# Whole pairs in the dispatch stage, the low parts ahead of the logits, weights' low parts made earlier, and 143 tiles sent

### Which function is being tuned?

```python
h = tok(x, W)                                   # patches, rfft, one projection: (16, 1024, 64)
h = h + attn(layernorm(h))                      # memory MLP: one AdamW step on its loss's gradient, then read with the new weights
h = h + ffn(layernorm(h))

def ffn(x):                                     # 16 experts, hidden 128, the best two per token
    probs = softmax(x @ gate_w + gate_b)
    top_probs, top_idx = top_k(probs, 2)
    top_probs = top_probs / sum(top_probs)
    return sum over the two picks e of  top_probs[e] * ((silu(x @ w1[e]) * (x @ w2[e])) @ w3[e])
```

### What was edited?

- Stage two takes every pair whole; GpSimd, ScalarE, VectorE and TensorE have one loop body each over all the pairs (the last pair stands alone on some).
- `low()` (rows' low parts) stands ahead of `picks()` and no longer behind `count()`.
- The update's head has no packing copies: TensorE reads `grads` directly, ScalarE makes the decayed parameters, and the matmuls ahead of the first pair stand in another order.
- The weights' low parts `w12l` are made at the end of stage two on VectorE; stage three doesn't wait for them.
- The number of tiles of an expert is rounded up (before: down, and one more); tile 143 of each pass, which can't be in use, is loaded but not sent.

```diff
+LIVE_TILES = (NTOK + NE * 127) // 128
...
-                pair(0, 0)
-                pair(1, 1)
-                with pool.Fori(1, PAIRS // 2 - 1, 1) as two_turns:
+                with pool.Fori(0, PAIRS // 2, 1) as two_turns:
                     for r in range(2):
-                        pair(two_turns * 2 + r, r)
-                pair(PAIRS - 2, 0)
-                pair(PAIRS - 1, 1)
+                        pool.wait_ge(s["ready"], two_turns * 2 + (r + 1))
+                        pool.wait_ge(s["kept"], two_turns * 4 + (r + 1) * 2)
+                        pool.sem_inc(s["go"], 1)
+                        send(r, range(NT2))
...
+                for g in range(G):                                   # ScalarE
+                    r = slice(g * D, (g + 1) * D)
+                    act.activation(par[r, :, 0:D], wkq[r, W0:W0 + 2, r], ACT.Copy, scale=1.0 - LR * WD)
+                act.activation(par[:, :, D:D + 1], bias[:, 0:2].unsqueeze(2), ACT.Copy, scale=1.0 - LR * WD).then_inc(par_in, 1)
...
-                for slot, at in ((1, 0), (2, D), (0, 2 * D)):
-                    dve.tensor_copy(pack[:, at:at + D], grads[:, slot, :])
...
-                        dve.tensor_copy(par[r, l, 0:D], wkq[r, w, r])
...
-                    for c in parts:
+                    for c in range(2):
                         centre(c)
                     normalise()
+                    low()
                     picks()
                     count()
-                    low()
                     label()
                     slots()
...
-                turn(0, 0, 0, (0,))
-                turn(0, 0, 0, (1,))
-                turn(1, 0, 1)
-                with dve.Fori(1, PAIRS // 2 - 1, 1) as two_turns:
+                with dve.Fori(0, PAIRS // 2, 1) as two_turns:
                     for r in range(2):
                         turn(two_turns * 2 + r, two_turns, r)
-                turn(PAIRS - 2, PAIRS // 2 - 1, 0)
-                turn(PAIRS - 1, PAIRS // 2 - 1, 1, (0,))
-                turn(PAIRS - 1, PAIRS // 2 - 1, 1, (1,))
...
+                for e in range(0, NE, 2):                            # end of stage two
+                    dve.wait_ge(s["w_hi"], e // 2 + 1)
+                    dve.tensor_tensor(w12l[:, e:e + 2, :], w12[:, e:e + 2, :], w12h[:, e:e + 2, :].bitcast(F32), ALU.subtract)
...
-                pe.wait_ge(g_vec, 1)
-                pe.matmul(GB[:, 0:3 * D + 2], fold, pack[:, :], start=True, stop=True).then_inc(g_pe, 1)
+                pe.matmul(GB[:, 0:3 * D], fold, grads[:, :, :].rearrange("p l n -> p (l n)"), start=True, stop=True).then_inc(g_pe, 1)
                 pe.wait_ge(g_vec, 2)
+                pe.matmul(RB[:, 2 * D:2 * D + 2], fold, zpair[:, :], start=True, stop=True).then_inc(g_pe, 1)
+                t_kept(0, 0, None)
+                pe.wait_ge(g_vec, 3)
                 pe.matmul(RB[:, 0:2 * D], wkq[:, WK, :], x0[:, :], start=True, stop=True).then_inc(g_pe, 1)
...
+                    for n in range(GROUPS - DEPTH, GROUPS):          # stage three, GpSimd
+                        at = Group(pick, 0, n)
+                        at.done(pool, "y")
+                        for t in range(GT):
+                            if n * GT + t < LIVE_TILES:
+                                send(at, t)
...
-                for e in range(0, NE, 2):                            # stage three, VectorE
-                    dve.tensor_tensor(w12l[:, e:e + 2, :], w12[:, e:e + 2, :], w12h[:, e:e + 2, :].bitcast(F32), ALU.subtract
-                                      ).then_inc(s["wlo"], 1)
...
-                            if pick == 0:                            # stage three, TensorE
-                                pe.wait_ge(s["wlo"], GT // 2)
```

More of the change, by code:

```diff
@@ L616, in phase_b @@
 def phase_b(nc, ctx, sb, sem, ps, const, env):
-    wkq, H, X, nW, nb, bias, ident, xs, w12, w12h, w3s, carry, table, grads, zsum, fold = (env[n] for n in
-        "wkq H X nW nb bias ident xs w12 w12h w3s carry table grads zsum fold".split())
+    wkq, H, X, nW, nb, bias, ident, xs, w12, w12h, w12l, w3s, carry, table, grads, zsum, fold = (env[n] for n in
+        "wkq H X nW nb bias ident xs w12 w12h w12l w3s carry table grads zsum fold".split())
     warm = env["warm"]
@@ L661, in phase_b @@
         free = [sem("b_free0"), sem("b_free1")]
-        G_DONE = 8
+        G_DONE = 9
         keys, mask, first = const("keys"), const("mask"), const("first")
@@ L713, in send @@
                             in_=rows[r][:, t, :], in_offset=None).then_inc(sent[r], 16)
[L715 to L718, removed]
+                with pool.Fori(0, PAIRS // 2, 1) as two_turns:
+                    for r in range(2):
+                        pool.wait_ge(s["ready"], two_turns * 2 + (r + 1))
+                        pool.wait_ge(s["kept"], two_turns * 4 + (r + 1) * 2)
                         pool.sem_inc(s["go"], 1)
-                        send(r, range(c * NT, (c + 1) * NT) if by_halves(it) else range(NT2))
-                pair(0, 0)
-                pair(1, 1)
-                with pool.Fori(1, PAIRS // 2 - 1, 1) as two_turns:
-                    for r in range(2):
-                        pair(two_turns * 2 + r, r)
-                pair(PAIRS - 2, 0)
-                pair(PAIRS - 1, 1)
+                        send(r, range(NT2))
                 for r in range(2):
@@ L766, in weights, with difference @@
                         act.copy(w12h[:, bass.ds(it * 2, 2), :], w12[:, bass.ds(it * 2, 2), :]).then_inc(s["w_hi"], 1)
[L768 to L771, removed]
+                    def difference():
+                        act.wait_ge(s["v"], reached(it, "dm"))
+                        act.activation(th[:, :], dm[:, :], ACT.Tanh, scale=0.5).then_inc(s["th"], 1)
                     def next_first(c):
@@ L783, in next_token @@
                             fetch(it + 1, c, it * 2 + (c + 1))
[L785 to L819, removed]
@@ new lines, in turn @@
+                    for c in range(2):
+                        next_token(c)
+                    for c in range(2):
+                        next_first(c)
+                    for c in range(2):
+                        square(c)
+                    for c in range(2):
+                        transposed(c)
+                    for c in range(2):
+                        high(c)
+                    for c in range(2):
+                        keep(c)
+                    for c in range(2):
+                        next_second(c)
@@ L821, in _ @@
+                    weights()
+                    difference()
                 for c in range(2):
                     fetch(0, c, None)
+                for g in range(G):
+                    r = slice(g * D, (g + 1) * D)
+                    act.activation(par[r, :, 0:D], wkq[r, W0:W0 + 2, r], ACT.Copy, scale=1.0 - LR * WD)
+                act.activation(par[:, :, D:D + 1], bias[:, 0:2].unsqueeze(2), ACT.Copy, scale=1.0 - LR * WD).then_inc(par_in, 1)
                 act.wait_ge(folded, 1)
@@ L834, in _ @@
                 act.copy(nWq[:, :, :], GB[:, 0:256].rearrange("p (l n) -> p l n", l=2)).then_inc(wq_in, 1)
-                turn(0, 0, 0, True)
-                turn(1, 0, 1, True)
-                with act.Fori(1, PAIRS // 2 - 1, 1) as two_turns:
+                with act.Fori(0, PAIRS // 2 - 1, 1) as two_turns:
                     for r in range(2):
@@ L854, in tiles @@
                     return t.rearrange("p (t f) -> p t f", f=f)
-                for slot, at in ((1, 0), (2, D), (0, 2 * D)):
-                    dve.tensor_copy(pack[:, at:at + D], grads[:, slot, :])
-                dve.tensor_reduce(pack[:, 3 * D:3 * D + 1], zsum[:, 1, :], AX.X, ALU.add)
-                dve.tensor_reduce(pack[:, 3 * D + 1:3 * D + 2], zsum[:, 0, :], AX.X, ALU.add).then_inc(g_vec, 1)
+                for l in range(2):
+                    dve.tensor_reduce(zpair[:, l:l + 1], zsum[:, 1 - l, :], AX.X, ALU.add).then_inc(g_vec, 1)
@@ new lines, in _ @@
+                dve.wait_ge(g_pe, 1)
+                dve.tensor_copy(x0[:, :], GB[:, D:3 * D]).then_inc(g_vec, 1)
+                dve.tensor_scalar(gr[:, 1, 0:D], GB[:, 0:D], GRAD_SCALE, None, ALU.mult).then_inc(g_part, 1)
+                dve.wait_ge(g_pe, 3)
+                dve.wait_ge(g_part, 1)
+                dve.tensor_scalar(gr[:, :, D:D + 1], RB[:, 2 * D:2 * D + 2].unsqueeze(2), GRAD_SCALE, None, ALU.mult)
+                dve.tensor_scalar(gr[:, 0, 0:D], RB[:, 0:D], GRAD_SCALE, None, ALU.mult)
@@ new lines, in _ @@
+                dve.scalar_tensor_tensor(gr[:, 1, 0:D], RB[:, D:2 * D], GRAD_SCALE, gr[:, 1, 0:D], ALU.mult, ALU.add).then_inc(g_vec, 1)
+                dve.wait_ge(g_vec, 4)
+                dve.scalar_tensor_tensor(mag[:, :, :], gr[:, :, :], -1.0, gr[:, :, :], ALU.mult, ALU.max).then_inc(g_vec, 1)
+                dve.wait_ge(g_vec, 5)
+                dve.tensor_scalar(den[:, :, :], mag[:, :, :], EPS_ADAM, None, ALU.add).then_inc(g_vec, 1)
+                dve.wait_ge(g_vec, 6)
```

(186 more changed lines are left out.)

52 lines of the change are left out of this document (17 added, 35 removed).

### What does the profiler show before the change?

How to read it: one execution, slowest core, us unless ns; L and a number is a source line. 1 busy time by engine, 2 the same in 40 slices (tenths; PEclk the granted TensorE clock), 3 DMA queues, 4 the chain that set the end, 5 groups by cost and what they waited for, 6 DMA issues and landing times. The chain is left out here.

```text
span 936.3 us, 16059 instructions
## 1 busy us (share of the span) xinstructions
PE 686.6 (73%) x4429; PEld 452.6 (48%) x4430; DVE 448.5 (48%) x1083; ACT 359.0 (38%) x788; POOL 416.3 (44%) x435
## 2 busy tenths in 40 slices
PE   3789999999986978788842287777772687676750
PEld 2224434434443655555531266666661566565650
DVE  1156765765576289888897232332321132322220
ACT  0043445344443334444321154444441354444430
POOL 2000000000000033777777367777777277777774
PEclk9999999999997979989875599899987798989995
DMA  9996768977900681222222345555551433433320
GB/s 174 187 186 119 129 126 148 175 127 125 177 1 1 107 185 40 74 77 75 78 74 74 105 131 163 162 149 164 150 151 43 127 87 104 110 100 106 100 69 5
DMA packets 118119, 104.99 MB, mean 112 GB/s; under 512 B 27470, under 2 KB 111893, under 8 KB 118088
## 3 DMA queue, kind: packets, MB, share of 16 engines
q1 hardware_dynamic: 99400, 74.26, 39.7%
q0 software_dynamic: 17888, 30.19, 9.4%
q10 hardware_dynamic: 800, 0.16, 0.2%
HBM read 70.96 MB, written 35.74 MB: 114 GB/s over the span
## 5 line engine op out<-in xcount | busy, mean ns | idle before, releaser
L1342 POOL DMA_INDIRECT routed_rows<-cx x144 | 140.9, 978 | 61.6 <-issue 39.9
L1346 POOL DMA_INDIRECT out_dram<-cx x144 | 141.4, 982 | 59.4 <-issue 40.8
L711 POOL DMA_INDIRECT routed_rows<-rows x128 | 127.5, 996 | 83.0 <-DVE rows L1009 45.0
L702 POOL MEMSET nW<- 128x256 f32 x1 | 0.3, 312 | 305.9 <-POOLq L242 305.9
L1455 DVE TENSOR_TENSOR chid<-cgl,ch 128x512 f32<-128x512 f32 (+1 forms) x74 | 49.8, 673 | 174.4 <-ACT cgl L1379 174.3
L448 PE MATMUL tok<-xb,M 128*64 128x512 f32 x512 | 123.6, 618 | 12.2 <-DMA xb<-in_x_dram 12.2
L1511 PE MATMUL ct<-cst,cx 128*128 128x128 f32 x288 | 51.2, 304 | 101.1 <-DMA cx<-routed_rows 101.0
L1379 ACT ACTIVATE cgl<-ch,cx 128x128 f32<-128x128 f32 x288 | 82.6, 369 | 49.0 <-PE ch L1519 48.5
L1530 PE MATMUL cyp<-w3s,chT 128*128 x576 | 94.8, 314 | 8.9 <-issue 5.0
L1530 PEld LDWEIGHTS cyp<-w3s,chT 128*128 128x128 f32 x576 | 80.0, 214 | 24.0 <-issue 23.2
L1518 PE MATMUL ch<-w12h,cxT 128*128 x288 | 86.4, 329 | 4.9 <-issue 3.0
(11 more groups left out here) (228 smaller groups left out, 1147.7 us busy)
## 6 DMA issues: line engine op xcount, KB each, us to landing
cx<-routed_rows SPq DMA_DIRECT2D x288, 99.0 KB, 2.1
xb<-in_x_dram SPq DMA_DIRECT2D x32, 576.0 KB, 9.5
xb<-in_x_dram SPq DMA_DIRECT2D x32, 512.0 KB, 9.4
routed_rows<-pad SPq DMA_DIRECT2D x2, 1683.0 KB, 17.6
routed_rows<-cx POOLq DMA_INDIRECT x144
out_dram<-cx POOLq DMA_INDIRECT x144
xb<-in_x_dram SPq DMA_DIRECT2D x32, 64.0 KB, 9.4
w<-in_L_ffn_w_dram SPq DMA_DIRECT2D x4, 512.0 KB, 10.4
```

What stands on the lines that cost most here:

```text
L711: pool.indirect_dma_start(out=xs[0], out_offset=bass.IndirectOffsetOnAxis(ap=rows[r][:, t, SLOT:SLOT + 1].bitcast(U32), axis=0), in_=rows[ ...
L1342: pool.indirect_dma_start(out=xs[1], out_offset=bass.IndirectOffsetOnAxis(ap=xt[j][:, t, NEXT:NEXT + 1].bitcast(U32), axis=0), in_=xt[j][: ...
L1346: pool.indirect_dma_start(out=out_rows, out_offset=bass.IndirectOffsetOnAxis(ap=xt[j][:, t, ID:ID + 1].bitcast(U32), axis=0), in_=xt[j][:, ...
```

### What were the times without the change?

| what | value |
|---|---|
| median of 3 runs | 937.27 us (936.9 to 941.22) |
| the profiled execution: own time, span | 938.14 us, 936.3 us |
| busy of the span: PE, DVE, ACT, POOL | 686.6, 448.5, 359.0, 416.3 us |
| stage two: first instruction, first centring on DVE, first send | 311.8, 326.47, 341.00 |
| VectorE's slots written (line 1009), first three | 339.86, 353.65, 373.14 |
| DVE makes weights' low parts at the start of stage three (line 1495, 8 operations) | 526.89, 4.90 us |
| first rows of stage three reach PE (line 1511) | 530.36, waited for DMA |
| sends of the second pass: first, last | 737.90, 925.85 |

### What was expected?

VectorE was taken to bound stage two's loop by about 0.9 us a pair. Stage two's 7 us less, 0 for the weights' low parts and stage three's 2.6 summed to -9.6 us: 927.6 us, range 922 to 933.

### Faster or slower?

Change in run time: -0.58%.

| | before | after |
|---|---|---|
| median | 936.93 us (7 runs, 934.91 to 941.22) | 932.6 us (7 runs, 930.6 to 933.43) |
| ratio after to before | | 0.9942, 95% interval 0.9923 to 0.9961 |
| profiled execution: own time, span | 938.14, 936.3 us | 931.38, 929.6 us |

The ratio is worth 5.4 us of 936.9 (its interval 3.7 to 7.2 us), against 9.6 forecast. Stage two starts at 311.79 in the one profile and at 310.04 in the other, though stage one is the same code; in all the profiles of this study it starts between 308.29 and 312.29. So the table counts from that start.

A forecast was written before the change was run, and what follows sets the result against it.

The forecast's parts named there:

- The first turn: Stage two's first pair, whole instead of two halves: its 16 sends start near 349, 5.7 us before the second part of before.
- The loop's pace: Stage two's loop: VectorE's turn falls to about 20.0 us, GpSimd's sends limit at about 20.8 us a pair.
- the odd long send: Stage two's loop: allowance for occasional longer sends within the forecast of about 20.8 us for a pair's 16 sends.
- The weights' low parts, "0": Start of stage three: the first matmuls wait for rows, not for these parts, so moving them out changes 0.
- The last pair's 16 sends: End of stage two: 19.4 us from the last pair's first send to its last, which starts at 514.3, not 522.56.
- Stage three: One send fewer in each of its passes: 1.3 us each, 2.6 in all, as GpSimd sends nearly without a pause.
- The forecast of a slower kernel: Stage two: low parts wait for ScalarE and hold the chain, 22.8 us a pair, time about 940; slower 0.03.

### Why the prediction had the sign right and the size too large

The kernel got faster, 932.6 us for 936.93, a ratio of 0.9942 or 5.4 us, where 9.6 were forecast. The faster time is the sum of four parts. Two earn about 2.6 us each: the send that is no longer made at the end of each pass of stage three, and whole pairs with the shorter head. Another 1.3 to 2.1 come from the rows' low parts in VectorE's wait. The move of the weights' low parts takes 2.3 back. The forecast missed mainly because VectorE's operations with two SBUF operands lengthen the sends beside them, which it had counted at 0.5 us a pair in the loop and at nothing for the weights' products, and because it left out a pause of GpSimd in the last pair. Step by step:

- **The first turn: the time right, by two misses that cancel.** The first 16 sends were forecast at 349, 37.5 us after stage two's start; they came 37.1 us after it. The turn was to start near 326, 14.2 us after stage two's start, and to take some 23; it started at 12.59 and took 24.6. The shorter head gave 2.09 us where 1 was forecast (first centring at 12.59 for 14.68 us). In another profile with the old head that centring came at 17.80, with TensorE's granted clock at 0.50 for 1.00; whether timed runs of the kernel before hold such executions, so that the head earns more than 2.09, is open. With every other part undone, whole pairs and the head brought 2.6 us (ratio 0.9972), and by its trace the last send of stage two came 2.86 us earlier, of which about 2.09 are the head: by this difference, taking the first and the last pair whole is worth less than 1 us. It was not run alone. The first sends go later, 37.1 for 29.2 us, and the loop that follows is bound by sends; that this is why it is worth so little is argued, not shown.
- **The loop's pace: mis-sized.** It was forecast to fall from 21.2 us a pair to 20.8, sends alone. It went to 21.1; with the rows' low parts put back behind the count it was 21.1 in one profile and 21.4 in another (there with two more parts undone). The sends did become the limit (VectorE waited 5.3 us for row buffers), but a send beside an operation of VectorE with two SBUF operands takes up to 1.44 us in place of 0.96, three times in a turn, and the moved low parts are such an operation. The prediction counted this as "the odd long send", 0.5 us a pair; it is 0.9 (6.3 us over seven pairs). It had also put down all of the 0.9 us between 21.2 and 20.3 in the kernel before to VectorE, where the long sends took 0.4 to 1.0 us of a pair. Over seven pairs this is 147.9 us for 145.6, 2.3 us of the miss. Moving the low parts still gained 1.3 to 2.1 us by the start of the last pair (147.9 to 148.6 us in four profiles with it, 150.0 and 150.1 in two without).
- **The weights' low parts, "0": failed.** It was right that nothing waited for them in stage three: moving them out won nothing. That they would cost nothing at the end of stage two was wrong. VectorE is free there, but GpSimd is the limit and sends beside them. One send took 3.29 us for 0.96; with the products put back into stage three it was 0.96 again and the last send started 1.9 us earlier; in the kernel before, this move alone made a send 4.86 us long and the time 1.0029 of before (1.0005 to 1.0053). With one operand read from PSUM the same 4.85 us of VectorE did no harm. A send that is caught ends 0.84 us after the last of the products, in all four profiles that have one, so the price depends on where a send falls: 2.3 us here, 3.9 and 4.85 in two other kernels. The Trainium skill, "SBUF — State Buffer", section "Who interferes with whom", has VectorE instructions with two SBUF inputs contend with GpSimd instructions that read SBUF, over a port pair that it calls an exclusive lock. The runs agree: with the second operand in PSUM the send took 0.95 us, with both in SBUF 3.29. The same section reports that in its probe tensor_tensor did not stall a DMA that GpSimd issues; here an indirect one is held up, by 0.15 to 0.6 us beside one or two such operations and by up to 4.85 us beside eight in a row, and the measurement decides.
- **The last pair's 16 sends: a pause left out.** 19.4 us were counted for 15 steps, and there were 22.9. Besides the 2.3 us of the weights' products, 1.6 are a pause of 1.9 us ahead of one send, number 114 of the stage. It was in the trace of before (2.03 us ahead of the same send) and was left out of the sum. It stood there in all eight profiles, with the products beside it and without.
- **Stage three: right.** 2.6 us were forecast for one send less in each pass; between stage three's first matmul and its last send the kernels with 143 and with 144 sends are 2.6 us apart, four profiles each. With all 144 sent again the time was 0.9999 of before, 5.3 us above 0.9942, on another chip; 0.7 us of the excess is in stage two's last send, the rest has no row that shows it.

From stage two's start to the last send's, 202.5 us were forecast and 208.0 came: 2.3 of it the pace, 2.3 the weights' products and 1.6 the pause, less 0.4 of the first turn and 0.4 that the 19.4 us held in hand. The forecast of a slower kernel, which did not come about, used 22.8 us as the pace of the slowest pair of before; the trace has at most 21.6 us from one pair's first send to the next in the loop, and 22.3 between two of VectorE's slots. Open is what makes the pause at the 114th send. Stage one's own spread, up to 4 us from profile to profile, lies in every timed ratio, so the parts are taken from the traces, counted from stage two's start.

### What carries over to other kernels?

Before work is put into an idle stretch of VectorE, look at what GpSimd does in that stretch. If its indirect DMAs are the limit there, an operation with two SBUF operands holds them up, and a run of such operations holds them up for nearly all of its length; one operand in PSUM, or the place at the start of stage three, cost nothing here. Where two engines' periods are within 5% of each other (21.2 and 20.3 us here), a faster one buys at most the difference, and the pace of the other has to be read with its long steps, not from its median one.

### What did the runs show of the hardware?

- An indirect DMA's issue on GpSimd takes 0.96 us alone, up to 1.46 us beside one or two VectorE operations of 0.4 to 0.7 us with two SBUF operands, up to 1.56 us beside one of 1.23 us, and 3.29, 4.86 or 5.81 us beside eight in a row (4.9 us). Beside eight that read one operand from PSUM it takes 0.96 us.
- A send that is held ends about 0.84 us after the end of the operation that holds it: so for the long one in each of the four profiles that have one, and for the 21 sends of 1.05 us or more ahead of the last pair in the changed kernel. A send that began 0.09 us ahead of the eight products was held until after the last of them. Not every send beside such an operation is held: the one at 360.45 in the changed kernel took 0.96 us beside an operation of 1.28 us that began at 360.43.
- GpSimd paused 1.9 to 2.0 us ahead of the 114th indirect DMA of stage two in all of the profiles, before and after, at times between 496 and 508 us.
